# Degrees of the first five chunks: GpSimd adds source tiles, TensorE sums four blocks in place of a hundred

## What was changed

GpSimd adds the 25 source tiles of a chunk's 512 columns elementwise into one bf16 tile `in_rows` (24 dependent additions, each waiting for the last), for chunks 0 to 4. It starts a chunk when the writes of the rounds before the chunk's own round are done and TensorE has finished the degrees of the last chunk. TensorE then sums that tile over its partitions with one matmul per block of 128 columns, where it had 25. `in_rows` lies in `late`, so the reload of `late` after the rounds now also waits for the fifth chunk's degrees. The other two chunks stay as they were.

```diff
+        rows_counted = {}
+        in_rows = late[:, 1200:1456].bitcast(BF16)
...
             sp.wait_ge(adj_written, counted(ROUNDS))
+            sp.wait_ge(c1_deg, EARLY)
             sp.dma_start(late[:, :], late_d).then_inc(words_moved, 16)
...
+            for c in range(EARLY):
+                k0, nt = CHUNKS[c]
+                pool.wait_ge(adj_written, counted(c + LAG))
+                if c:
+                    pool.wait_ge(c1_deg, c)
+                for k in range(1, NT):
+                    other = adj[:, 0, k0 * P:(k0 + nt) * P] if k == 1 else in_rows
+                    last = pool.tensor_tensor(in_rows, adj[:, k, k0 * P:(k0 + nt) * P], other, ALU.add)
+                    g.add(last)
+                    if k < NT - 1:
+                        g.wait()
+                rows_counted[c] = g.n
...
             def c1_degrees(c, j):
 
                 k = CHUNKS[c][0] + j
-                for p in range(NT):
-                    last = pe.matmul(ps[:, 7, k:k + 1], adj[:, p, k * P:(k + 1) * P], ones_h[:, 0:1],
-                                     start=(p == 0), stop=(p == NT - 1))
+                if c < EARLY:
+                    if j == 0:
+                        pe.wait_ge(g_own, rows_counted[c])
+                    last = pe.matmul(ps[:, 7, k:k + 1], in_rows[:, j * P:(j + 1) * P], ones_h[:, 0:1], start=True, stop=True)
+                else:
+                    for p in range(NT):
+                        last = pe.matmul(ps[:, 7, k:k + 1], adj[:, p, k * P:(k + 1) * P], ones_h[:, 0:1],
+                                         start=(p == 0), stop=(p == NT - 1))
                 if j == CHUNKS[c][1] - 1:
                     last.then_inc(c1_deg, 1)
```

## What the kernel has to compute

```python
def _sage_mean(x, src, dst, W_self, W_neigh, b, n_nodes):
    deg = jax.ops.segment_sum(jnp.ones_like(dst, dtype=x.dtype), dst, num_segments=n_nodes)
    agg = jax.ops.segment_sum(x[src], dst, num_segments=n_nodes)
    agg = agg / jnp.maximum(deg, 1.0)[:, None]
    return x @ W_self + agg @ W_neigh + b
```

## The kernel as it stood

| what | value |
|---|---|
| median of three runs | 1733.94 us |
| the profiled execution | 1731.02 us, its span 1728.9 us |
| TensorE busy (matmul) | 1472.9 us (85%) |
| VectorE busy | 755.5 us (44%) |
| ScalarE busy | 673.7 us (39%) |
| GpSimd busy | 783.9 us (45%), of it 741.6 us indirect DMA of a later stage |
| granted TensorE clock, mean | 0.949 of full speed |

### One profiled run, no edit

One profiled execution on the slowest core, in us unless ns is written; L12 is line 12 of the kernel. 1 busy time (PEld: TensorE's weight loads), 2 busy tenths in 40 slices (PEclk: granted clock), 3 DMA queues, 4 the chain that ended last, 5 costly groups with the idle time before them and its releaser, 6 DMA issues.

```text
span 1728.9 us, 31528 instructions
## 1 busy us (share of the span) xinstructions
PE 1472.9 (85%) x9810; PEld 1048.2 (61%) x9811; DVE 755.5 (44%) x2783; ACT 673.7 (39%) x1251; POOL 783.9 (45%) x819
## 2 busy tenths in 40 slices
PE   1779999999977978788898888889889988957997
PEld 1346666655556766666676666667666766744554
DVE  6997878723233322243234334332432342335445
ACT  3665555520002433353335334433443353331113
POOL 4300000000004777777777777777777777701000
PEclk9999999989987999989999999999999999978998
DMA  2000000001015333333333333333333333300001
GB/s 79 1 0 1 2 2 1 2 26 38 0 41 133 95 82 80 83 86 83 81 83 86 83 79 83 89 81 81 86 83 82 83 86 83 79 17 1 1 1 37
DMA packets 158697, 95.82 MB, mean 55 GB/s; under 512 B 120584, under 2 KB 143879, under 8 KB 158607
## 3 DMA queue, kind: packets, MB, share of 16 engines
q0 software_dynamic: 25088, 51.43, 11.5%
q1 hardware_dynamic: 133519, 43.21, 10.2%
HBM read 87.24 MB, written 7.32 MB: 55 GB/s over the span
## 4 chain that ended last, share of the span: by engine, by line
PE 32%; DMA 11%; POOL 10%; issue 8%; DVE 5%; ACT 2%; DVEq 1%; SPq 1%; POOLq 0%; ACTq 0%
POOL arena L766 10%; DMA arena<-x_w1a,idx 10%; PE ps L1091 6%; PE ps L1231 6%; PE ps L1100 5%; PE ps L1084 5%; PE ps L1072 3%; PE ps L1080 3%; PE ps L1141 2%; PE ps L1215 1%; DVE arena L2059 1%; DVE idx L2028 1%; DVEq L332 1%; DMA arena<-in_edge_attr 1%; ACT arena L1532 1%
## 5 line engine op out<-in xcount | busy, mean ns | idle before, releaser
L766 POOL DMA_INDIRECT arena<-x_w1a,idx x784 | 741.6, 946 | 680.1 <-issue 639.6
L1522 ACT ACTIVATE arena<-ps 88x512 f32<-88x512 f32 x196 | 116.2, 593 | 477.0 <-PE ps L1072 469.8
L1100 PEld LDWEIGHTS ps<-arena 128*128 128x128 f32 x1568 | 209.3, 196 | 111.6 <-issue 73.3
L2059 DVE TENSOR_TENSOR arena<-ps,bias_b 128x512 f32<-128x512 f32 x196 | 135.5, 691 | 207.2 <-PE ps L1091 206.3
L1080 PE MATMUL ps<-ident_f,arena 128*128 128x128 f32 x784 | 131.7, 293 | 108.8 <-DMA arena<-x_w1a,idx 108.0
L1091 PE MATMUL ps<-w_c,arena 128*128 128x128 f32 x1568 | 222.9, 289 | 0.0
L2054 DVE TENSOR_TENSOR arena<-win_i,late 128x96 f32<-128x96 f32 x196 | 51.2, 261 | 389.4 <-PE ps L1100 377.3
L1342 ACT ACTIVATE adj<-ps 128x300 f32 x392 | 172.2, 449 | 124.2 <-PE ps L829 117.3
L1084 PE MATMUL ps<-arena 88*128 88x512 f32 x392 | 208.6, 614 | 3.5 <-ACT arena L1522 3.5
L1091 PEld LDWEIGHTS ps<-w_c,arena 128*128 128x128 f32 x1568 | 206.0, 205 | 0.3
L1100 PE MATMUL ps<-arena 128*128 128x24 f32 x1568 | 198.1, 265 | 5.6 <-ACT arena L1532 2.9
(11 more groups left out here) (191 smaller groups left out, 1452.9 us busy)
## 6 DMA issues: line engine op xcount, KB each, us to landing
arena<-in_edge_attr SPq DMA_DIRECT2D x196, 128.0 KB
arena<-x_w1a,idx POOLq DMA_INDIRECT x784
arena<-x_w1b SPq DMA_DIRECT2D x196, 12.0 KB
x_spill<-arena SPq DMA_DIRECT2D x1, 1600.0 KB, 7.2
x_w1a<-arena SPq DMA_DIRECT2D x6, 256.0 KB, 2.3
x_w1b<-arena SPq DMA_DIRECT2D x6, 256.0 KB, 2.6
arena<-x_spill SPq DMA_DIRECT2D x6, 256.0 KB, 3.0
out_x<-arena SPq DMA_DIRECT2D x3, 512.0 KB
```

The costliest lines, as they stand in the source:

```text
L766: pool.indirect_dma_start(out=z_e[v][:, j * D:(j + 1) * D], out_offset=None, in_=xa_d[:, :], in_offset=bass.IndirectOffsetOnAxis(ap=idx[:, ...
L1100: last = pe.matmul(ps[:, WIN_BANK[v % 2], 0:WIN], msg[:, j * P:(j + 1) * P], oh_e[v][:, j, :], start=(j == 0), stop=(j == J - 1))
L2059: dve.tensor_tensor(msg.rearrange("p (j d) -> p j d", d=D), bank(5, J), over(bias_b, J), ALU.add).then_inc(m_sum[v], 1)
```

## On the chip

The edit cost 4.4% of the run time.

The kernel after takes 1809.64 us (median of 8 runs, 1808.70 to 1811.21) where the kernel before took 1733.83 us in the same comparison: ratio 1.0435, 95% interval 1.0424 to 1.0446, which is 75.8 us more. The profiled execution spans 1807.5 us, 78.6 us above the span before.

A forecast was written before the change was run, and what follows sets the result against it. TensorE was taken to set the pace of the building rounds before, VectorE after the change. Sum: 1734 us + 60 us over five rounds + 6 us for unusable slack and stretched additions = 1800 us, range 1766 to 1838.

The forecast's parts named there:

- The mechanism: Five adjacency-building rounds: GpSimd's additions slow VectorE's tensor_scalar, VectorE becomes the bound, each round grows about 12 us; slower, chance 0.92.
- VectorE's loss a round: Building rounds: 27.6 us of additions per chunk cost VectorE 20 us a round, at 0.73 us per us.
- What VectorE can absorb: Building rounds: VectorE has 8.4 us to spare in a 43.9 us round and can absorb that much loss.
- the 6 us: Added over the rounds: about 6 us, for slack unusable with four buffered units and additions stretching when alternating with VectorE.
- TensorE's saving: Degree matmuls of five chunks: 480 of 500 go, 14.8 us in all, said to vanish in the wait for VectorE.
- That TensorE would not wait for the sum itself: Building rounds: about 28 us of additions per chunk fit in a round, so TensorE should seldom wait for the sum.
- The other side: Building rounds: all-bf16 additions hold VectorE up little, its slack hides them, TensorE's 14.8 us come off, 1720 us; faster 0.05.

## Review

### Why the prediction was right

The forecast was 1800 us, 1766 to 1838, for 1809.64 measured: slower, by 75.8 us where 66 were forecast. The mechanism was right: GpSimd's work slows VectorE, and VectorE then sets the pace. That the number came so close owes something to luck, since errors in its terms offset each other.

**The main cause.** GpSimd's additions hold up VectorE's one-hots (mean of a tensor_scalar 293 ns before, 423 ns after), which makes VectorE the slowest engine for half of each of the five rounds. With TensorE's half of the change alone (one matmul per block, the sum left out), and no additions, the kernel took 1723.36 us; with the additions and TensorE's hundred matmuls a chunk left as before it took 1814.42 us. The additions are therefore the whole of the loss, 1809.64 - 1723.36 = 86.3 us, against some 10 us that TensorE's shorter degrees gave.

**VectorE's loss a round** was forecast at 20 us, from 10.7 us lost beside 14.6 us of other GpSimd operations earlier in the same trace, 0.73 us per us. The forecast calls these additions; they are subtractions of the same size. Measured were 104.5 us beside 144.3 us of additions, 0.72 us per us, 21.4 us a round. The rate held, though not for all of its reason: the forecast had only the tensor_scalar slow down, and the tensor_tensor with its two inputs does too (421 to 672 ns in the mean), for a third of the loss, 33.9 of 104.5 us. The tensor_scalar by itself lost 0.49 us per us. The early stretch (50 to 95 us of the kernel before; count | busy us, mean ns | idle before) did not show this:

```profile
L1799 DVE TENSOR_TENSOR arena<-late 128x512 bf16<-128x512 bf16 x29 | 11.9, 411 | 0.0
```

In its timeline the reason can be seen. A tensor_tensor started at 55.95 us, just ahead of two GpSimd operations from 55.96 to 58.49 us, the four tensor_scalars filled that time, and the next tensor_tensor started at 58.92 us. That a rate without the tensor_tensor gave the right total was in part luck.

**What VectorE can absorb** is the step that was mis-sized. The forecast gave it the 8.4 us that it idles a round, less 6 us over all five, so 7.2 us a round; no row stood behind the size of the 6 us. In four kernels, all with TensorE's short degrees, GpSimd did per chunk 24 copies (1742.96 us), 12 additions (1758.76 us), 24 iotas, which write a number pattern and read nothing (1781.76 us), or the 24 additions (1809.64 us). VectorE lost 8.2, 10.8, 15.4 and 21.4 us a round, and beside the 1723.36 us with GpSimd silent a round grew by 4.3, 3.7, 3.7 and 4.1 us less than that. Part of the difference is that the 8.4 us were read beside TensorE's hundred matmuls: without them VectorE idled 33.5 us over as many units, 7.0 us a round. For the rest, the loss falls into one stretch of 31 us, and the idle time is spread over the round; that only four units are buffered fits this, but no run changed the number of buffers. In the kernel after VectorE still idles 14.4 us of 290 over about the same number of units for which it idled 40.0 us of 210 before. With 4.1 in place of 7.2 us, five rounds cost 15.5 us more than forecast.

**TensorE's saving** was said to vanish in the wait. It did not do so wholly: alone it is worth about 10 us (6 to 15), and with the additions there the kernel with the hundred matmuls was 4.8 us slower than the one without, between two comparisons whose intervals overlap. It is still earned in the second half of a round, where TensorE sets the pace (busy 26.3 of 27 us). The terms add up: 66 us forecast, less 2 us from rounding 11.6 to 12 us a round, 15.5 us for the smaller absorption, 7 us for a loss of 21.4 in place of 20 us a round, less the 10 us of the saving, is 76 us, and 75.8 us were measured. This is bookkeeping and no further test, since the 4.1 us came from the same two times. It also depends on where one starts: counted from the kernel before, with no saving, a round grew by 15.2 us for 21.4 us lost, so 6.3 us were absorbed where 7.2 were forecast.

**That TensorE would not wait for the sum itself** held. The 24 additions span about 31.4 us of a 59.7 us round, and the 20 matmuls on the tile waited for nothing in the trace.

**The other side**, bf16 additions that hold VectorE little, fell: an addition takes 1.23 us in bf16, close to the 1.15 us (f32 in, bf16 out) and 1.28 us (all f32) of the rows before, and VectorE loses 0.72 us per us of it, as it lost 0.73 beside those.

**The mechanism** fits a collision over an interface to the on-chip memory (SBUF) that the two engines share; which collision it is depends on what GpSimd's operation does. With iotas, which only write, four tensor_scalars took 2.25 us in place of 0.91, and a tensor_tensor stayed at 0.41 us. With copies, which read one tile, the tensor_tensor took up to 0.83 us, and with additions 1.37 us; all three had the same signals between the operations, so for the tensor_tensor it is the reading that matters. For the tensor_scalar no run separates GpSimd's writing from those signals, and that part stays argued. The Trainium skill says in "GPSIMD Engine Reference", Key points, that GpSimd shares its interfaces to this memory with VectorE, and names VectorE instructions in a two-port performance mode or with two inputs from it as those that collide. The trace agrees for the instruction with two inputs where GpSimd reads (1.37 us in place of 0.42); beside iotas, which do not read, the same instruction took 0.41 us, so here two inputs collide only with a GpSimd operation that reads, and for this pair the measurement decides. The traces do not name the mode in which a tensor_scalar runs.

**The clock** seems no large part. In a stretch of 32 us where TensorE waited for VectorE (21.7 us busy) the granted clock was 0.84 of 2.4 GHz in the mean, so part of it at the lower level of 1.2 GHz; in the kernel before it was 1.00 over the same rounds, with TensorE busy throughout; the mean matmul of 512 columns rose from 378 to 417 ns. But the run with copies held 1.00 over a whole round, and there a round grew by VectorE's loss less 4.3 us, against 4.1 us with additions: little is left for the clock to explain. Where it shows is the second half of a round, in which TensorE sets the pace. Windows of the kernel after, length, then busy us and count of TensorE's matmuls, its weight loads, VectorE, ScalarE and GpSimd, then the granted clock:

```profile
215.40:243.36 27.96, 26.62 (x167) 16.70 (x167) 25.50 (x107) 16.01 (x38) 0.01 (x1) 0.94 0.01 2
274.60:304.46 29.86, 28.03 (x167) 17.07 (x167) 26.23 (x109) 16.70 (x39) 0.03 (x1) 0.89 0.00 1
```

At a granted clock of 0.89 such a half took 29.9 us, and 27.3 to 28.0 us in the three others at 0.94 to 1.00: about 2 us in one round of four. No run isolated the clock.

### What to carry to other kernels

An idle GpSimd is not free room while VectorE works near its limit: read from any stretch where both were active what VectorE's operations cost there, by form, and price the new GpSimd work at that rate (here 0.7 us of VectorE per us of additions, but 0.49 per us of copies). Idle time of the victim absorbs only a part of the loss; here about 4 us of the 8.4 us that a round showed as idle counted, and it was not tested whether more buffers would raise that. Work moved from the bounding engine must be weighed against the second busiest too: 14.8 us saved on TensorE was worth about 10 us by itself.

### What the runs showed of the hardware that was not expected

An iota, which reads nothing, holds VectorE's tensor_scalar almost as an addition does (mean over 130 to 340 us 431 ns, with additions 443 ns), while it leaves a tensor_tensor with two inputs alone: at most 428 ns over the whole kernel, against a maximum of 1381 ns in the kernel with additions. Two VectorE instructions of the same stretch are thus held by different kinds of GpSimd operation. Also, in the stretches shown, VectorE's progress locks into GpSimd's beat: one unit of five instructions takes 3.93 us beside additions every 1.30 us, and 2.50 us beside iotas every 1.25 us, three and two periods.
